# A hybrid convolution, attention and spline block: first spline tile in quarters, sums over three banks, folds on GpSimd

**Trace summary.** One profiled execution on the slowest core, in us unless ns is written; L12 is line 12 of the kernel. 1 busy time (PEld: TensorE's weight loads), 2 busy tenths in 40 slices (PEclk: granted clock), 3 DMA queues, 4 the chain that ended last, 5 costly groups with the idle time before them and its releaser, 6 DMA issues.

```text
span 374.7 us, 3132 instructions
## 1 busy us (share of the span) xinstructions
PE 353.3 (94%) x900; PEld 164.4 (44%) x900; DVE 330.7 (88%) x438; ACT 309.1 (83%) x384; POOL 25.6 (7%) x47
## 2 busy tenths in 40 slices
PE   4699999957999999999999999999999999998996
PEld 3333445424644545544444554444444444443442
DVE  2699999999869999999789899896989699799992
ACT  2266947598669999899999999999999989999920
POOL 9550100100010002000000000000000000000000
PEclk9999999996999999999999999999999999999999
DMA  8900000000000000000000000000000000000000
GB/s 293 421 1 0 3 0 0 0 2 1 0 0 1 0 2 1 0 0 0 2 1 0 0 30 0 1 0 0 0 3 0 0 28 0 0 3 28 0 2 29
DMA packets 3347, 7.95 MB, mean 21 GB/s; under 512 B 384, under 2 KB 2944, under 8 KB 3072
## 3 DMA queue, kind: packets, MB, share of 16 engines
q1 hardware_dynamic: 2752, 7.08, 4.8%
q10 hardware_dynamic: 576, 0.66, 0.6%
HBM read 6.69 MB, written 1.05 MB: 21 GB/s over the span
## 4 chain that ended last, share of the span: by engine, by line
PE 38%; ACT 18%; DVE 6%; issue 3%; ACTq 0%; DVEq 0%
PE ps L1198 17%; PE ps L1219 17%; ACT arena L654 5%; ACT arena L637 4%; ACT arena L630 4%; ACT arena L644 2%; DVE arena L1740 2%; DVE arena L1727 1%; DVE arena L1718 1%; ACT arena L616 1%; PE ps L1165 1%; PE ps L373 1%; ACT L465 1%; PE ps L1154 0%; PE ps L383 0%
## 5 line engine op out<-in xcount | busy, mean ns | idle before, releaser
L1198 PE MATMUL ps<-arena,w 128*128 128x512 f32 x288 | 127.4, 593 | 0.2 <-DVE arena L1740 0.2
L1219 PE MATMUL ps<-arena,w 128*128 128x512 f32 x288 | 126.4, 593 | 1.0 <-DVE x L1648 1.0
L1718 DVE TENSOR_TENSOR arena<-arena 128x2048 f32<-128x2048 f32 (+1 forms) x42 | 91.0, 2186 | 12.9 <-ACT arena L654 12.5
L1219 PEld LDWEIGHTS ps<-arena,w 128*128 128x128 f32 x288 | 54.4, 190 | 69.1 <-issue 63.9
L1198 PEld LDWEIGHTS ps<-arena,w 128*128 128x128 f32 x288 | 54.3, 190 | 65.8 <-issue 62.2
L654 ACT ACTIVATE arena<-arena,kn 128x2048 f32<-128x2048 f32 (+1 forms) x42 | 79.1, 1911 | 1.3 <-DVE arena L1712 0.7
L1727 DVE SCALAR_TENSOR_TENSOR arena<-arena 128x1024 f32<-128x1024 f32 x40 | 48.3, 1220 | 0.8
L1740 DVE SCALAR_TENSOR_TENSOR arena<-arena,vecs 128x512 f32<-128x512 f32 x64 | 46.5, 761 | 0.1
L630 ACT ACTIVATE arena<-arena,neg_knots 128x512 f32<-128x512 f32 x64 | 43.2, 711 | 2.3 <-DVE arena L1712 1.9
L1485 DVE SCALAR_TENSOR_TENSOR arena<-arena,vecs 128x528 f32<-128x528 f32 x56 | 41.5, 792 | 0.8 <-ACT arena L539 0.5
L637 ACT ACTIVATE arena<-arena,grid_k 128x2048 f32<-128x2048 f32 (+1 forms) x21 | 40.3, 1920 | 1.4
(11 more groups left out here) (152 smaller groups left out, 317.0 us busy)
## 6 DMA issues: line engine op xcount, KB each, us to landing
w<-in_w SPq DMA_DIRECT2D x2, 2304.0 KB, 12.9
x<-in_x SPq DMA_DIRECT2D x4, 256.0 KB, 4.9
out<-x SPq DMA_DIRECT2D x4, 256.0 KB, 2.2
arena<-in_wa ACTq DMA_DIRECT2D x1, 288.0 KB, 4.1
arena<-in_wb SPq DMA_DIRECT2D x2, 128.0 KB, 5.4
consts<-in_consts ACTq DMA_DIRECT2D x1, 192.0 KB, 3.1
arena<-in_consts ACTq DMA_DIRECT2D x1, 136.0 KB, 5.2
vecs<-in_vecs ACTq DMA_DIRECT2D x1, 28.0 KB, 4.5
```

The costliest lines, as they stand in the source:

```text
L1198: ins = nc.tensor.matmul(ps[:, HIDDEN_BANKS[m % 2], :], w1[:, k, m * P:(m + 1) * P], operand(n, k), start=(i == 0), stop=(i == SLOTS - 1))
L1219: ins = nc.tensor.matmul(ps[:, OUT, :], w2[:, m, k, :], operand(n, k), start=(m == 0 and i == 0), stop=(m == MT - 1 and i == SLOTS - 1))
L1718: nc.vector.tensor_tensor(powers[:, j, part(h)], powers[:, j, part(h)], clamps[:, j, part(h)], ALU.mult)\
```

**Timings so far.**

| what | us |
|---|---|
| median of three runs | 377.56 |
| the profiled execution, its time | 376.57 |
| the profiled execution, its span | 374.7 |
| TensorE busy in the span | 353.3 |
| VectorE busy | 330.7 |
| ScalarE busy | 309.1 |
| GpSimd busy | 25.6 |
| first-layer products, 288 records (L1198) | 127.4 |
| second-layer products, 288 records (L1219) | 126.4 |
| folds on VectorE, 4 (L1470) | 5.1 |
| k scaling on VectorE, 8 (L1522) | 2.5 |
| depthwise taps on VectorE, 56 (L1485) | 41.5 |

**Reference program.**

```python
def _L0_conv_ref(x, ...):                      # x is the group norm of the input
    x = conv2d(x, w0, b0)
    qkv = conv2d(conv2d(x, wqkv), wdw, groups=3 * DIM, pad='SAME')      # 3x3 depthwise
    q = q / jnp.maximum(jnp.linalg.norm(q, axis=-1, keepdims=True), 1e-12)
    k = k / jnp.maximum(jnp.linalg.norm(k, axis=-1, keepdims=True), 1e-12)
    g = jax.nn.sigmoid(conv2d(jax.nn.relu(conv2d(x, wg1, bg1)), wg2, bg2))
    dynamic_k = jnp.floor(C * jnp.mean(g)).astype(jnp.int32)
    ...                                        # channel attention, the dynamic_k best scores kept
def _L1_attn_ref(x, ...):                      # x is the layer norm, 256 tokens an image
    att = jax.nn.softmax(jnp.einsum('bmc,bnc->bmn', q, k), axis=-1)
    col = jnp.sum(att, axis=1)
    out = (col / (EPS + col))[..., None] * v
    return jax.nn.relu(batch_norm(out @ Wo + bo)) + x
def kan_layer(x, grid, w_base, w_spline):      # 128 -> 512 -> 128 features, applied twice
    return jax.nn.silu(x) @ w_base.T + jnp.einsum('nig,oig->no', b_splines(x, grid, K), w_spline)
```

**Patch.**

- The first tile is made in quarters of one lower spline each, where it was made in halves of two. Semaphores count in quarters.
- The first-layer sums of chunk 0 stand in banks 5, 6, 7 and 5 for m = 0 to 3, where they alternated between 5 and 6; the list of TensorE goes over operands of the first tile for three sums by turns.
- The four folds leave VectorE for GpSimd, each as two instructions (a product into a scratch tile, then an addition), between its rank masks. The squares of the first tile wait for all folds, as the scratch lies in their tile.
- The scaling of k moves from VectorE to ScalarE; the query factor is a step of its own.
- The first image chunk is loaded as two images from two queues. The first group mean stands ahead of the weight product of TensorE, the bias product behind it.
- An option for filler products (WARM) is there and is empty.
- The lists of steps of TensorE, VectorE and ScalarE are put in another order throughout.

```diff
+POOL_FOLD = True
+WARM = ()
...
         def part(h):
-            return slice(0, NQ * CH) if h is None else slice(h * NQ // 2 * CH, (h + 1) * NQ // 2 * CH)
+            return slice(0, NQ * CH) if h is None else slice(h * CH, (h + 1) * CH)
...
+        def hidden_bank(c, m):
+            return (5, 6, 7, 5)[m] if c == 0 else (5, 6)[m % 2]
...
         def _(sp):
-            for c in range(NC):
+            sp.dma_start(x[:, 0:N], x_d[0]).then_inc(s_x_in[0], 16)
+            for c in range(1, NC):
...
         def _(pool):
...
+            def fold(i):
+                at = i * NQ // 2 if i < 2 else (i - 2) * MT // 2
+                pool.wait_ge(s_w1_in if i < 2 else s_w2_in, 16)
...
+                if i > 0:
+                    pool.wait_ge(s_fold, i)
+                steps.then(nc.gpsimd.tensor_scalar(signed, lower, grid_k[:, 4:5], None, ALU.mult))
+                nc.gpsimd.tensor_tensor(upper, upper, signed, ALU.add).then_inc(s_fold, 1)
...
+            fold(0)
+            rank_mask(0)
+            fold(1)
+            fold(2)
+            rank_mask(1)
+            fold(3)
+            rank_mask(2)
+            rank_mask(3)
...
         def _(act):
+            act.dma_start(x[:, N:2 * N], x_d[1]).then_inc(s_x_in[0], 16)
...
+            def scale_k(c, j):
+                b = c * BC + j
+                act.wait_ge(s_ninv, c + 1)
+                nc.scalar.activation(batch_rows(1, b), batch_rows(1, b), ACT.Copy, scale=norm[:, 1, b:b + 1]).then_inc(s_scaled, 1)
...
-                distances(0, 0, 3)
+                distances(0, 0, 1)
                 centre_distances(0, 0)
+                near_clamp(0, 0)
                 square(0, 1)
-                distances(0, 3, 4)
-                near_clamp(0, 0)
-                qkt_out(2, 1)
+                squares(0, 0, 0)
+                squares(0, 1, 0)
+                distances(0, 1, 2)
                 log_variance(0, 1)
                 inverse(0, 1)
...
         def _(pe):
-            pe.wait_ge(s_wa_in, 16)
-            nc.tensor.matmul(ps[:, FOLDED, 0:FOLD], wa[:, W_0:W_0 + P], wa[:, W_QKV:WA_LEN], start=True, stop=True)\
-                .then_inc(s_foldps, 1)
...
+            pe.wait_ge(s_consts_in, 16)
             group_means(0, 0)
+            pe.wait_ge(s_wa_in, 16)
+            nc.tensor.matmul(ps[:, FOLDED, 0:FOLD], wa[:, W_0:W_0 + P], wa[:, W_QKV:WA_LEN], start=True, stop=True)\
+                .then_inc(s_foldps, 1)
             group_means(0, 1)
             pe.wait_ge(s_fw, 1)
...
-            hidden(0, 0, 0, 2)
-            scores1(1, 0)
...
+            hidden(0, 0, 0, 1)
             query(1)
+            key(1)
+            hidden(0, 2, 0, 1)
+            hidden(0, 1, 0, 1)
+            scores1(1, 0)
             value(1)
...
+            hidden(0, 1, 1, 2)
+            hidden(0, 2, 1, 2)
+            hidden(0, 0, 1, 2)
             key_sums(1)
...
         def _(dve):
-            def fold(i):
...
-                nc.vector.scalar_tensor_tensor(upper, lower, grid_k[:, 4:5], upper, ALU.mult, ALU.add).then_inc(s_fold, 1)
...
                 far_clamp(0, 0)
                 conv(3, 7, 8)
+                cubes(0, 0, 0)
+                cubes(0, 1, 0)
+                pairs(0, 0)
                 scale(0, 1)
-                cubes(0, 1, 0)
```

More of the change, by code:

```diff
@@ L687, in spline_steps @@
                 query_out(1)
                 key_out(1)
+                norms(3, 0, 2)
+                distances(0, 3, 4)
+                norms(3, 2, 4)
+                near_clamp(0, 2)
                 exps(1, 0)
                 exps(1, 1)
+                squares(0, 0, 2)
+                squares(0, 1, 2)
+                norm_inverse(3)
+                scale_k(3, 0)
+                centre_distances(0, 3)
+                scale_k(3, 1)
+                key_log(1)
+                key_inverse(1)
@@ L691, in spline_steps @@
+                squares(0, 0, 3)
+                near_clamp(0, 3)
+                relu_out(1)
+                squares(0, 1, 3)
+                qkt_out(3, 0)
+                qkt_out(3, 1)
+                square(1, 1)
+                head_exp(2)
+                log_variance(1, 1)
+                inverse(1, 1)
                 load_set(SILU_SET)
                 silu(0)
[L693 to L696, removed]
@@ L721, in spline_steps @@
-                distances(3, 0, 1)
+                load_set(LOG_SET)
                 log_variance(0, 2)
                 inverse(0, 2)
-                distances(3, 1, 2)
-                squares(2, 1)
+                centre_distances(2)
+                near_clamp(2)
+                query_out(2)
+                h_copy(0, 2)
+                key_out(2)
+                distances(3, 0, 1)
                 h_copy(0, 3)
                 squares(2, 0)
-                distances(3, 2, 3)
-                load_set(SILU_SET)
@@ L763, in spline_steps @@
+                near_clamp(5)
+                spread_out(3)
+                distances(6, 0, 2)
+                squares(5, 1)
+                distances(6, 2, 3)
                 squares(5, 0)
-                squares(5, 1)
-                distances(6, 0, 1)
-                h_copy(1, 2)
+                distances(6, 3, 4)
+                h_copy(1, 3)
+                centre_distances(6)
                 square(0, 3)
-                distances(6, 1, 4)
+                near_clamp(6)
                 log_variance(0, 3)
@@ L794, in spline_steps @@
+                distances(8, 1, 2)
+                squares(7, 1)
+                distances(8, 2, 4)
+                silu(6)
+                centre_distances(8)
+                silu(7)
                 near_clamp(8)
+                silu(8)
                 load_set(LOG_SET)
                 exps(3, 0)
+                squares(8, 1)
+                h_copy(2, 0)
                 exps(3, 1)
+                distances(9, 0, 1)
                 squares(8, 0)
-                distances(9, 0, 2)
@@ L840, in spline_steps @@
-                centre_distances(13)
-                silu(11)
-                near_clamp(13)
-                squares(13, 1)
[L844 to L848, removed]
+                centre_distances(13)
+                near_clamp(13)
+                distances(14, 0, 1)
+                silu(11)
+                squares(13, 0)
+                h_copy(2, 3)
+                silu(12)
@@ L849, in spline_steps @@
+                distances(14, 1, 3)
+                squares(13, 1)
                 distances(14, 3, 4)
                 centre_distances(14)
+                h_copy(3, 0)
                 near_clamp(14)
+                h_copy(3, 1)
+                squares(14, 0)
                 squares(14, 1)
[L853 to L856, removed]
+                distances(15, 0, 4)
                 centre_distances(15)
+                silu(13)
@@ L925, in _ @@
             projected(3, 2)
-            first_taps(2)
             gate_sum(3)
-            projected(3, 3)
             load_set(LOG_SET)
             head_exp(0)
+            k_out(1)
             spread_out(0)
-            k_out(1)
-            norms(1, 0, 4)
+            norms(1, 0, 2)
+            projected(3, 3)
+            norms(1, 2, 4)
+            projected(3, 0)
+            norm_inverse(1)
+            scale_k(1, 0)
+            scale_k(1, 1)
             square(0, 0)
-            norm_inverse(1)
-            projected(3, 0)
             projected(3, 1)
+            qkt_out(1, 0)
             log_variance(0, 0)
             inverse(0, 0)
-            qkt_out(1, 0)
+            first_taps(3)
             qkt_out(1, 1)
@@ L953, in _ @@
             norm_inverse(2)
+            scale_k(2, 0)
+            scale_k(2, 1)
+            v_out(1)
             square(1, 0)
-            v_out(1)
+            spread_out(1)
+            qkt_out(2, 0)
             log_variance(1, 0)
             inverse(1, 0)
-            spread_out(1)
-            qkt_out(2, 0)
+            qkt_out(2, 1)
             act.wait_ge(s_prep, 1)
@@ L968, in _, with warm, bias_fold @@
         def _(pe):
-            pe.wait_ge(s_wa_in, 16)
-            nc.tensor.matmul(ps[:, FOLDED, 0:FOLD], wa[:, W_0:W_0 + P], wa[:, W_QKV:WA_LEN], start=True, stop=True)\
-                .then_inc(s_foldps, 1)
-            pe.wait_ge(s_vecs_in, 16)
-            for t in range(3):
-                nc.tensor.matmul(ps[:, FBIAS, t:t + 1], wa[:, W_QKV + t * P:W_QKV + (t + 1) * P], vecs[:, V_B0:V_B0 + 1],
-                                 start=True, stop=True)
-            nc.tensor.matmul(ps[0:HID, FBIAS, 3:4], wa[:, W_G1:W_G1 + HID], vecs[:, V_B0:V_B0 + 1], start=True, stop=True)\
-                .then_inc(s_foldps, 1)
-            pe.wait_ge(s_consts_in, 16)
+            def warm(count):
+                for i in range(count):
+                    nc.tensor.matmul(ps[:, PROJ[3], 0:P], mean_w[:, :], mean_w[:, :], start=True, stop=True)
+            def bias_fold():
+                pe.wait_ge(s_vecs_in, 16)
+                for t in range(3):
```

(244 more changed lines are left out.)

567 lines of the change are left out of this document (257 added, 310 removed).

**Forecast.** The prediction took TensorE to set the time from about 90 us, with removable time ahead of that. Sum: 377.6 - 1.5 - 3.5 - 2.5 + 1 = 371.1, rounded to 371 us, between 364.5 and 376.5 us.

**After the run.** Change in run time: +1.7%.

The changed kernel takes 383.78 us (median of four runs, 382.22 to 384.83) against 377.58 us: slower by 1.7%, ratio 1.0168 with a 95% interval of 1.0148 to 1.0189. The profiled execution has a span of 381.5 us against 374.7.

A forecast was written before the change was run, and what follows sets the result against it.

The forecast's parts named there:

- the handover: From attention to the spline layers: quarters and three banks fill TensorE's idle time, gaining 3.5 us waits, 2.5 us slow clock.
- The price of the folds: Folds on GpSimd: VectorE sheds 7.6 us with k scalings but may lose 6 to 10; 1 us taken off.
- The start: First projection: group mean ahead of the weight product and a split first image load bring it about 1.5 us forward.
- The strongest way to the other side: GpSimd's folds delay taps and layer norm before the first spline tile 5 us or more: 379 us; slower given 0.10.

**Why the prediction was wrong.**

The kernel was forecast to go from 377.6 to 371 us and took 383.8. The main cause is the move of the weight folds to GpSimd, where a fold is a product with one tensor input and an addition with two. The additions are the larger part of it: with them replaced by one-input products that take GpSimd longer, the same kernel took 377.55 us, and without any fold 374.61 us. With the folds put back on VectorE it took 377.8 us. Moving the folds alone in the old kernel made it 387.2 us. The second cause is that the handover gave nothing of the 6 us forecast for it.

- **The price of the folds, forecast as zero for VectorE and 1 us for the kernel.** This step failed, though the mechanism was named. The forecast put VectorE's loss beside GpSimd at 6 to 10 us, against 7.6 us of work leaving it. The loss in VectorE time was 11.0 us (335.6 busy with GpSimd's folds, 324.6 without any), a little above that range, and 4.9 us with one-input products in place of the additions. The larger error was to balance it against the work that leaves. Two of the folds that left had stood behind the first spline tile and the stalls all lie ahead of it. They also hit steps that TensorE waits for: two instructions of 0.19 us lasted 2.3 us each between the scores of chunk 0 and their spread, the spread came at 55.6 us instead of 48.7 (48.1 without any folds), and TensorE waited 4.5 us and went on at a granted clock of 0.50, the 1.2 GHz level. Measured, the folds cost the kernel 9.2 us on GpSimd and 3.2 us on VectorE, a loss of about 6 us where 1 was taken off.
- **The start, forecast as 1.5 us.** Right in kind, somewhat too large. Alone in the old kernel the change of the start gave 0.8 us (376.25 against 377.07), with the first projection 1.04 us earlier where 1.5 was forecast.
- **The handover, forecast as 3.5 us of waits and 2.5 us of slow clock.** This step failed as well, and the folds don't excuse it: with them back on VectorE the rest of the change was at 1.0024 of the old time, start gain included. Against the kernel with the new start alone (376.25 us), all the rest with the folds on VectorE, the two of the first layer put behind the heads of chunk 0, took 378.03 us: 1.8 us lost where 6 us were forecast. The first operand did come early, 4 us by the forecast and 5.75 us measured in that kernel (the first spline product at 86.75 against 92.50 us). But TensorE then waited at other steps, 3.0 us for a residual of chunk 1 and 2.1 us for one of chunk 0, both from VectorE. From 60 to 120 us it was idle 7.3 us against 6.8, at the same mean clock of 0.94. The forecast took the 4.6 us that TensorE waited for the layer norm scaling for removable idle time and did not ask which engine fills that stretch. VectorE was busy 54.7 of these 60 us and 54.1 before, which points to the amount of its work as the bound; dividing the first tile finer or using its operands three times takes nothing from that. This is read from the windows, and no run took VectorE work out of this stretch alone to prove it. Leaving out the folds took 5.2 us from VectorE and 3.2 us from the kernel, which fits, but three of these folds lay outside the stretch. With the two first-layer folds ahead of the heads of chunk 0 instead, the slow clock of the handover did go (1.00 from 60 to 120 us), but 1.9 us of waiting and a clock of 0.75 came in at 40 to 45 us. The share of the k scaling, now on ScalarE, was not measured by itself.
- **The strongest way to the other side** was that GpSimd's folds delay what stands ahead of the first tile by 5 us or more, with 379 us. That is what happened in kind, and it got too small a chance and too low a time. The first spline product came at 93.7 us in the changed kernel, 7.0 us later than with the folds on VectorE (86.75 us, the first-layer ones behind the heads).

On the mechanism the Trainium skill, SBUF — State Buffer, section "Who interferes with whom", says that a VectorE instruction with two inputs in SBUF contends with a GpSimd instruction that reads SBUF, and that whichever comes second stands still until the first is done. The trace agrees for GpSimd's additions: a 32-element comparison of VectorE lasted 2.31 us and ended with the addition beside it. It agrees only in part for GpSimd's one-input products, although they read SBUF: beside one of 3.13 us, two-input instructions of VectorE took 0.18 and 0.19 us, and one that began 0.15 us behind the start of another product took 0.93 us, not the 2.77 us of that product. The same section says that tensor_reduce never contends on this chip, and here a reduction took 1.03 us beside an addition, against a median of 1.01 in the kernel before.

**What to carry to other kernels.**

Work moved to GpSimd is not free for VectorE: price each GpSimd instruction with two tensor inputs as a stretch in which VectorE's tensor_tensor, tensor_scalar and scalar_tensor_tensor instructions can stand still, and look at which chain it falls into, not at the sum of busy time. If the move can't be avoided, an operation with one tensor input is cheaper to its neighbour: an estimate from VectorE's busy times is 0.6 us lost for each one-input product (4.9 us for eight) and 2.1 us for each addition (11.0 less half of 4.9, for four). Or the work belongs into a stretch that VectorE spends idle or on reductions; no run here tried that. And before counting a wait as gain, check the busiest engine of that stretch: here, with VectorE busy 54 of 60 us, earlier operands moved TensorE's waits to its next inputs.

**What the runs showed of the hardware.**

- GpSimd's 128x1024 addition of two float32 tensors took 2.34 to 2.37 us in the changed kernel, and stopped VectorE's tensor_tensor and tensor_scalar instructions to its end. A scalar_tensor_tensor tap of 0.76 us lasted 2.9 us beside it (in the old kernel with its folds on GpSimd).
- GpSimd's one-input product of the same size did not stop them to its end: while one of 3.83 us ran, four VectorE taps kept 0.755 to 0.757 us. But seven of the eight such products in a kernel with one-input folds alone lengthened a VectorE instruction by 0.3 to 0.9 us, mostly near their start, and VectorE was busy for 4.9 us more.
- The one-input product took GpSimd 2.8 us at its shortest and 3.8 us where VectorE was full of two-input taps; both are longer than the 2.34 to 2.37 us of the addition.
- After 4.5 us of idle time TensorE's granted clock was 0.50 for the next 2 us, at a place where it had been 1.00 in the kernel before.
